# The window sums' wait and add moved to the head of the next stage, and the reading of x of dst moved from tile 0 to tile 2

## The edit

At the head of each stage, before the first one-hot, DVE loads the stage's four table values into registers, waits for the window sums of the chunk, and adds them. Before, the table values were loaded in `x_of_dst` at tile 0, and the add stood in the piece `window` behind tile 4's one-hot. `x_of_dst` moves from tile 0 to tile 2, `x_in` and `rel2` from tile 1 to 3, and the first `dst_hot` from behind `diff` at tile 5 to tile 4. In the last stage, the add moves from behind the first one-hot to ahead of it.

```diff
-        PIECES = {0: ["x_of_dst"], 1: ["x_in", "rel2"], 4: ["window"], 5: ["diff", "dst_hot"], 6: ["attr_left", "dst_hot"], 7: ["pay", "lo"],
+        PIECES = {2: ["x_of_dst"], 3: ["x_in", "rel2"], 4: ["dst_hot"], 5: ["diff"], 6: ["attr_left", "dst_hot"], 7: ["pay", "lo"],
...
                 if piece == "x_of_dst":
-                    load_stage(n)
+                    if isinstance(n, int) and n == 0:
+                        load_stage(n)
                     span = done["span"]
                     dve.wait_ge(x_dst_ready, n + 1)
                     dve.wait_ge(dst_rel_ready, n + 1)
                     for ins in x_dst_add(x_dst):
                         step(ins)
+                    if "window_rel" in done:
+                        settle_here("window_rel")
                     step(v.tensor_scalar(more_rel[:, :], dst_rel[:, b, :], 0.0, None, ALU.add))
...
                 dve.wait_ge(dve_step, base_step)
+                if tiles:
+                    load_stage(c + 1)
+                    add_window(c, b, base_step)
+                    done["window_rel"] = count[0]
                 for j in range(J):
...
-                        elif piece == "window":
-                            add_window(c, b, base_step)
...
+            load_stage(C)
+            add_window(C - 1, 0, fin_base)
+            fin[0] = count[0]
             for j in range(J):
                 one_hot(C - 1, 0, j)
                 late(C - 1, j)
                 if j == 0:
-                    load_stage(C)
-                    add_window(C - 1, 0, fin_base)
-                    fin[0] = count[0]
```

## The computation

```python
dx = jnp.maximum(edge_attr_2[:, 0], 1e-6)
slope = edge_attr_2[:, 1] / dx
diff = (x[dst] - x[src]) / dx[:, None]
d1 = segment_sum(diff, dst) - segment_sum(diff, src)
S = segment_sum(broadcast(slope), dst)
u = x - clip(dt, 0.01, 2.0) * (x * d1 + g * S)
x = layernorm(x + u)
x = layernorm(x + segment_sum(edge_attr_16, dst) / max(count(dst), 1))
```

## Baseline

| what | value |
|---|---|
| median of 3 runs | 4647.56 us |
| the profiled execution | 4647.48 us, its span 4645.6 us |
| PE busy | 4434.7 us (95%) |
| DVE busy | 3852.9 us (83%) |
| POOL busy | 3572.0 us (77%) |
| ACT busy | 1458.3 us (31%) |
| granted TensorE clock | 0.996 of full speed |

### Its profile

The page is one execution under the profiler, slowest core; times in us unless marked ns, Lnnn a source line. Parts: engine busy times, 40 slices in busy tenths (PEclk is TensorE's granted clock), DMA queues, the critical chain, the costliest instruction groups (busy, mean ns, idle before and its releaser), DMA issues. The chain is left out here.

```text
span 4645.6 us, 73858 instructions
## 1 busy us (share of the span) xinstructions
PE 4434.7 (95%) x31379; PEld 1230.3 (26%) x12630; DVE 3852.9 (83%) x8605; ACT 1458.3 (31%) x1018; POOL 3572.0 (77%) x3133
## 2 busy tenths in 40 slices
PE   4999999999999999999999999999999999999997
PEld 1222222222222222222222222222222222222222
DVE  6888888888788888888888888888888888788887
ACT  4333333333233332333233332333333333233321
POOL 7777777777777777777777777777777777777770
PEclk9999999999999999999999999999999999999998
DMA  3111111111111111111111111111111111111110
GB/s 89 36 34 41 34 34 36 34 41 34 34 36 34 41 34 34 36 34 41 34 34 36 34 40 35 34 36 34 41 34 36 34 35 40 34 36 34 41 25 8
DMA packets 210291, 167.80 MB, mean 36 GB/s; under 512 B 124650, under 2 KB 193774, under 8 KB 210024
## 3 DMA queue, kind: packets, MB, share of 16 engines
q1 hardware_dynamic: 109798, 139.79, 9.9%
q0 software_dynamic: 100000, 25.80, 7.0%
q10 hardware_dynamic: 476, 2.01, 0.1%
HBM read 164.55 MB, written 2.81 MB: 36 GB/s over the span
## 5 line engine op out<-in xcount | busy, mean ns | idle before, releaser
L427 POOL DMA_INDIRECT x_src<-in_x_dram,src_i x3125 | 3567.0, 1141 | 961.3 <-issue 907.2
L653 PE MATMUL ps_src<-hi_hot,spread_lo 128*128 128x392 bf16 x18750 | 4127.1, 329 | 0.0
L997 DVE TENSOR_SCALAR hi_hot<-col_h,hi_f,scale 128x1568 bf16<-128x1568 f16 x3125 | 2167.5, 706 | 27.1 <-issue 16.0
L648 PE MATMUL ps_src<-hi_hot,spread_lo 128*128 128x392 bf16 x6250 | 2051.4, 328 | 131.0 <-issue 95.0
L648 PEld LDWEIGHTS ps_src<-hi_hot,spread_lo 128*128 128x128 f16 x6250 | 615.1, 98 | 1167.7 <-issue 807.1
L601 PEld LDWEIGHTS ps_w<-dst_hots,parts 128*102 128x102 bf16 x3125 | 393.6, 127 | 979.0 <-issue 939.8
L590 PEld LDWEIGHTS ps_x<-xwin,nodes_mem 112*128 112x128 bf16 x3125 | 301.2, 98 | 1196.5 <-issue 1186.8
L976 DVE TENSOR_TENSOR spread_lo<-spread_lo,halves 128x640 f16<-128x640 f16 x1250 | 605.1, 492 | 0.0
L590 PE MATMUL ps_x<-xwin,nodes_mem 112*128 112x48 bf16 x3125 | 580.4, 188 | 13.9 <-ACT nodes_mem L530 13.9
L877 DVE TENSOR_TENSOR x_dst<-x_dst,x_src 128x400 f32<-128x400 f32 x125 | 72.6, 581 | 565.7 <-DMA x_src<-in_x_dram,src_i 565.7
L601 PE MATMUL ps_w<-dst_hots,parts 128*102 128x112 bf16 x3125 | 499.9, 213 | 4.0 <-DVE parts L905 4.0
(11 more groups left out here) (119 smaller groups left out, 1074.6 us busy)
## 6 DMA issues: line engine op xcount, KB each, us to landing
rel_all<-rel_d SPq DMA_DIRECT2D x125, 800.0 KB
x_src<-in_x_dram,src_i POOLq DMA_INDIRECT x3125
a<-in_edge_attr_dram SPq DMA_DIRECT2D x125, 200.0 KB, 2.4
a<-in_edge_attr_dram SPq DMA_DIRECT2D x125, 25.0 KB
src_i<-in_src_dram SPq DMA_DIRECT2D x125, 12.5 KB
dst_i<-in_dst_dram SPq DMA_DIRECT2D x125, 12.5 KB, 1.7
xwin<-xparts_d SPq DMA_DIRECT2D x125, 10.5 KB, 1.7
dst_sum<-in_dst_dram SPq DMA_DIRECT2D x1, 1400.0 KB
```

The costliest lines, as they stand in the source:

```text
L427: nc.gpsimd.indirect_dma_start(x_src[:, b, j * F:(j + 1) * F], None, x[:, :], bass.IndirectOffsetOnAxis(ap=src_i[:, b, j:j + 1], axis=0)). ...
L648: return nc.tensor.matmul(out_bank, weights, moving, start=False, stop=stop)
L653: return nc.tensor.add_instruction(mybir.InstMatmult(name=nc.get_next_instruction_name(), engine=pe.engine, start_tensor_calc=False, stop_ ...
L997: v.tensor_scalar(hi_hot[:, slot(j), :], col_h[:, :], hi_f[:, b, j:j + 1], scale[:, b, j:j + 1], ALU.is_equal, ALU.mult).then_inc(hi_hot_r ...
```

## Expected

POOL's gather stream was taken as the bound, 36.1 us for each of 83 stages; no work added to POOL or PE and about -0.8 us at start and tail gave 4647 us, no change, range 4634 to 4662.

## Measured

Faster: a run takes 3.0% less time than it did.

The changed kernel takes 4511.32 us (median of 8 runs, 4506.03 to 4522.59) against 4650.21 us (8 runs) for the kernel before on the same chip: ratio 0.9702, 95% interval 0.9689 to 0.9716, so about 139 us faster. The forecast was no change.

What follows compares the result with a forecast made beforehand.

Steps and rivals of the forecast that it cites:

- the gathers set the pace: On POOL: 25 gathers of 1145 ns, about 305 ns apart, take 36.2 us a stage; PE a close second, 95% busy.
- the change adds nothing to POOL: The change adds no work to POOL or PE; on DVE the 1.10 us table load and 0.27 us add move.
- the way to slower: DVE's new order delays GpSimd's gathers: 10 ns more on each of 3125 gives 4678 us; slower by over 0.3%: 0.16.
- the wait at the head fits into slack: At DVE's stage head: waiting for PE's last window sum starts the one-hots some 1.3 us later, within DVE's room.
- The worry about the later release of the x of dst buffer: `x_dst_added` comes 5.3 us after the last window sum; PE wants it about 6.5 us after; fits by some 1.2 us.
- reach the subtraction about 1 us later: DVE arrives at the subtraction of x of src about 1 us later, inside a wait of 3.55 us.
- The 0.8 us: Behind the subtraction, the chain to `parts` is 0.4 us shorter, counted once at the start and once in the tail.

## Looking back

### Why the prediction was wrong

**Main cause.** Before the change GpSimd's stream of gathers set the pace, and the new order of VectorE's pieces made the gathers shorter, from 1141 to 1097 ns in the mean; 44 ns x 3125 = 138 us is the whole gain of 139. A gather is lengthened by a one-hot or a two-input instruction that VectorE runs when it begins, and often by a two-input one directly behind that. Four additions with two inputs in SBUF, put into VectorE's idle time in each stage, made the kernel before 156 us slower (4810.53 us, ratio 1.0338), while four one-hots with one input (4648.84 us) or four reductions (4646.11 us) in the same place cost nothing. In the kernel before, the "spreads" (VectorE multiplications with two inputs in SBUF) lengthened the gathers by 1.78 us a stage, and after the change by 0.91 us. That is most of the 1.15 us by which a stage became shorter.

**Right: the gathers set the pace.** The prediction read this from three signs: POOL's idle time was nearly all "issue", 25 x (1145 + 305) ns equals the stage of 36.2 us, and VectorE stood 4.6 us a stage waiting for the last gather. With 24 gathers instead of 25 and no other change within a stage the kernel took 4506.8 us, and PE was busy for 1000.00 us of 1000.

**Wrong: "the change adds nothing to POOL".** This is the step that failed. The prediction took 1145 ns as a constant of the gather. POOL's own timeline before the change shows that it is a mixture: 0.94 us where VectorE is idle and up to 2.17 us beside its work, some 0.2 us of 1.14 in the mean, which is 5.0 us a stage. A change of VectorE's order acts on just that part. The prediction did name it, at 10 ns for 31 us, but only as the way to slower; the measured shift was 44 ns the other way, and a range of 4634 to 4662 us left room for 4 to 5 ns either way.

**What lengthens a gather.** Of the 5029 gathers over 1.10 us in a stretch of 1980 us (1010 to 2990) of all ten traces, 4380 end 0.80 to 0.83 us after the end of a one-hot or of a two-input instruction. A one-hot that runs when a gather begins is enough: 169 gathers with one-hots alone beside them, the first begun at least 0.08 us earlier and ending at least 0.3 us into the gather, took 1.22 us in the mean. What stands directly behind decides how long it lasts: another one-hot never prolonged the hold (448 gathers whose first one-hot ended at least 0.2 us into them), a two-input instruction did in 1239 of 1946 gathers whose one-hot ended at least 0.35 us into them. A gather that began with VectorE idle took 0.94 us even where a two-input instruction came before its end (104 gathers, 0.95 us at most), and so did one with reductions alone beside it (597 gathers, 0.95 us at most). So the order of the instructions decides, as well as their kind.

**Which part of the change did it.** Not the one that it is named after first. The table load, the wait and the add at the head alone gave 4636.43 us, 17 us less. x of dst at tile 2 alone gave 4552.76 us, 100 us less; the first dst one-hot at tile 4 alone gave 4581.53 us, 72 us less. These two together, with the add left where it was, gave 4503.75 us, as fast as the whole change. Before, the spreads behind tiles 2 and 3 followed each other with one one-hot between, and the gather that began beside that one-hot was held to the end of the second spread and took 1.79 us. With the reductions of x of dst behind the first spread, the gathers there take 0.94 to 0.99 us. With x of dst at tile 2 alone the spreads' share fell from 1.78 to 1.13 us a stage. The dst one-hot, itself a two-input instruction, no longer stands directly behind the subtraction, where it had prolonged a hold: that stretch was 0.51 us a stage, and 0.29 with the one-hot at tile 4 alone.

**Where the gain ends.** The two places alone gave 100 and 72 us, which would be 172; together they gave 143, since PE takes over at 35.07 us a stage. Three kernels meet there: the changed one, the one with the two places alone, and the one with 24 gathers. PE's gap of about 1 us a stage was no limit of its own: it followed from the late gathers and went with them (131.0 us ahead of the first matmuls before, 19.2 after). At this floor no gather waits longer than 0.31 us either: the gathers are longer instead (1153 ns in the mean with 24 of them). How the stream falls into step with PE, by meeting other instructions of VectorE, is argued and not shown.

**Right, and without weight.** The forecast that the wait at the head fits into slack held: between 1000 and 4000 us VectorE now waits 3.6 us a stage there, since it no longer waits for the gathers, and PE is hardly ever short of one-hots. The worry about the later release of the x of dst buffer didn't come true: PE stood 0.0 us ahead of those fetches in the same stretch. The prediction had VectorE reach the subtraction about 1 us later; its own terms (1.3 us at the head, less the load of 1.10, plus the dst one-hot of 0.44) give 0.6, and both fit into the wait of 3.55 us. The 0.8 us that were to be won at the start and in the tail are too few to be seen.

The Trainium skill, page "SBUF — State Buffer", section "SBUF: two separate sides", says that VectorE and GpSimd share one pair of ports as an exclusive lock, which whichever starts first holds for its whole instruction: a VectorE operation in a mode with two ports, or one with two SBUF inputs against a GpSimd operation that reads SBUF. The trace agrees: a held gather ends a constant 0.80 to 0.83 us after VectorE's instruction, and one that began with VectorE idle isn't held. The same page, section "Who interferes with whom", counts `tensor_scalar` in a mode with two ports among what contends with GpSimd, and `tensor_reduce` not; the one-hots, which are `tensor_scalar`, and the reductions agree, but no run shows in which mode the one-hots ran. It infers that `tensor_tensor` doesn't stall descriptor generation; for these indirect gathers the runs show the opposite, with 3.10 us beside four additions. That it is this lock that acts is the page's reading; the runs show only which instructions hold a gather up and when.

**Left open.** Other long gathers, above all 8 and 9 of a chunk's 0 to 24 (1.91 and 1.43 us in the mean before), were hardly touched by the change. Why a two-input instruction behind a one-hot can prolong the hold, and why it doesn't always, is open; some 240 gathers that began about 0.1 us after a one-hot weren't held at all. And 649 of the 5029 long gathers don't end 0.80 to 0.83 us after either kind; some of them stand beside the window add, which has one input in SBUF and one in PSUM.

### What to carry to other kernels

When an engine's stream of issues sets the pace, don't take its mean as a constant: look at the single durations in its timeline, and at what the other engines run beside the long ones, above all what runs when a long one begins and what ends at a fixed distance before its end. Here work of about 2 us in another engine's idle time was free or cost 3%, by its kind and by what it directly followed. And take a change apart before crediting the part that gave it its name: the add at the head alone was worth 17 us, the two moves beside it 143.

Be careful with a filler that costs nothing: it shows what this work costs at this place. The one-hots added in idle time were free, and yet the kernel's own one-hots hold gathers up.

### What the hardware showed unexpectedly

- An indirect gather of 128 rows holds GpSimd for 0.94 us when VectorE is idle or reduces. Over the ten kernels (13,749 gathers between 1010 and 2990 us), gathers with no VectorE work beside them took 0.94 us in the mean, with reductions only 0.94, with the kernel's one-hots only 1.00, with a two-input instruction anywhere beside them 1.19.
- Four two-input f32 additions in a row (2.02 us), directly behind a one-hot, stretched one gather to 3.10 us: it is held until the run ends, not slowed in proportion, and it ended 0.82 us after the run.
- A gather that has begun with VectorE idle isn't held any more by what starts later: 104 such gathers with a two-input instruction before their end took 0.94 us in the mean.
